# Two quads of attention loaded during the projection, round 0 after 20 units of the second quad, shift rows on ScalarE's queue

**Profiler page.** The page is one execution under the profiler, slowest core; times in us unless marked ns, Lnnn a source line. Parts: engine busy times, 40 slices in busy tenths (PEclk is TensorE's granted clock), DMA queues, the critical chain, the costliest instruction groups (busy, mean ns, idle before and its releaser), DMA issues.

```text
span 2904.5 us, 51247 instructions
## 1 busy us (share of the span) xinstructions
PE 2714.1 (93%) x19008; PEld 1946.3 (67%) x19008; DVE 2286.4 (79%) x4927; ACT 1462.0 (50%) x2532; POOL 749.8 (26%) x850
## 2 busy tenths in 40 slices
PE   7978999999999999476999999999999998999998
PEld 4642333333333332244899999999999997999997
DVE  8977888889889895276888888888888884666664
ACT  4541777777777777354222222232222224666664
POOL 4540222222121222264322232223222230111111
PEclk9985999999999999787999999999999999999999
DMA  6877454646455551474444445444344446666653
GB/s 209 272 243 101 75 102 85 111 82 106 87 100 94 94 99 30 138 245 135 90 102 102 102 106 131 105 106 106 96 101 107 123 116 231 205 228 206 226 207 109
DMA packets 349745, 385.94 MB, mean 133 GB/s; under 512 B 18868, under 2 KB 299832, under 8 KB 339000
## 3 DMA queue, kind: packets, MB, share of 16 engines
q1 hardware_dynamic: 349496, 382.67, 51.0%
HBM read 221.91 MB, written 159.91 MB: 131 GB/s over the span
## 4 chain that ended last, share of the span: by engine, by line
PE 50%; DVE 1%; issue 1%; POOL 0%; DMA 0%; ACT 0%; SPq 0%; DVEq 0%; POOLq 0%
PE disp_ring L1280 16%; PE disp_slots_ps L1293 15%; PE disp_slots_ps L1636 8%; PE disp_slots_ps L1638 4%; PE disp_ring L1307 4%; PE disp_slots_ps L1623 2%; PE disp_ring L1623 2%; DMA comb_y_raw<-y 0%; DVE disp_probs L1202 0%; DVE disp_batch_max L1196 0%; DVE disp_total L1213 0%; DVE disp_step_max L1204 0%; POOL comb_h L1522 0%; DVE disp_y_sb L1145 0%; DVE comb_y_both L1536 0%
## 5 line engine op out<-in xcount | busy, mean ns | idle before, releaser
L609 ACT ACTIVATE att_probs<-att_col_ps 128x512 f32<-128x512 f32 (+3 forms) x1536 | 662.1, 495 | 264.3 <-PE att_col_ps L739 246.1
L1280 PE MATMUL disp_ring<-moe_phi,moe_xfT 128*128 128x128 f32 x4096 | 483.6, 277 | 12.0 <-ACT disp_kept L1248 7.2
L1268 POOL TENSOR_TENSOR disp_probs<-disp_probs,disp_inverse 128x1024 f32<-128x1024 f32 x128 | 301.6, 2356 | 739.7 <-DVE disp_inverse L1218 739.7
L1253 ACT ACTIVATE disp_probs<-disp_probs 128x1024 f32<-128x1024 f32 x128 | 135.3, 1057 | 700.7 <-DVE disp_probs L1202 700.7
L1280 PEld LDWEIGHTS disp_ring<-moe_phi,moe_xfT 128*128 128x128 f32 x4096 | 472.7, 194 | 13.0 <-ACT disp_kept L1248 7.7
L1293 PE MATMUL disp_slots_ps<-disp_probs,moe_xf 128*128 128x128 f32 x4096 | 478.3, 275 | 2.7 <-POOL disp_probs L1268 2.7
L1293 PEld LDWEIGHTS disp_slots_ps<-disp_probs,moe_xf 128*128 128x128 f32 x4096 | 469.9, 192 | 4.7 <-POOL disp_probs L1268 3.1
L718 PE MATMUL att_row_ps<-att_k,att_q 96*128 96x512 bf16 (+3 forms) x1536 | 428.2, 339 | 42.1 <-DMA att_k<-parts 25.4
L739 PE MATMUL att_col_ps<-att_q,att_k 99*128 99x512 bf16 (+3 forms) x1536 | 438.5, 332 | 18.3 <-ACT att_probs L609 17.7
L739 PEld LDWEIGHTS att_col_ps<-att_q,att_k 99*128 99x128 bf16 x1536 | 147.2, 97 | 382.4 <-issue 179.7
L1636 PE MATMUL disp_slots_ps<-comb_y_both,comb_hi 128*128 128x512 f32 x1024 | 375.3, 407 | 8.8 <-DVE comb_lo L1561 4.6
(11 more groups left out here) (120 smaller groups left out, 3381.5 us busy)
## 6 DMA issues: line engine op xcount, KB each, us to landing
logits<-disp_kept SPq DMA_DIRECT2D x128, 512.0 KB, 5.3
comb_rows<-logits SPq DMA_DIRECT2D x64, 1024.0 KB, 5.5
parts<-qkv_parts SPq DMA_DIRECT2D x64, 384.0 KB, 2.8
att_q<-parts SPq DMA_DIRECT2D x192, 128.0 KB, 5.0
att_k<-parts SPq DMA_DIRECT2D x192, 128.0 KB, 7.4
v_ones<-qkv_v_ones SPq DMA_DIRECT2D x16, 1024.0 KB, 5.7
att_v<-v_ones SPq DMA_DIRECT2D x32, 512.0 KB, 9.7
att_T<-att_o_sb SPq DMA_DIRECT2D x32, 512.0 KB, 3.1
```

Source lines behind the costliest of these rows:

```text
L609: ins = act.activation(probs[i][:, h, 0:width], col_ps[slot][:, 0:width], ACT.Exp, scale=float(HD) ** -0.5)
L1268: pool.tensor_tensor(probs[t % NPROB][:, :, :], probs[t % NPROB][:, :, :], inverse[t % 2][:, :].unsqueeze(1).to_broadcast([P, B, P]), ALU. ...
L1280: ins = pe.matmul(ring[slot][:, b, :], xfT[:, e, b * S + t * P:b * S + (t + 1) * P], phi_sb[:, e, bass.ds(c * P, P)], start=(e == 0), stop ...
```

**Timings so far.**

| | us |
|---|---|
| time, median of 3 (2903.94 to 2912.99) | 2907.22 |
| the profiled execution: its time | 2906.19 |
| its span | 2904.5 |
| TensorE busy | 2714.1 |
| VectorE busy | 2286.4 |
| ScalarE busy | 1462.0 |
| GpSimd busy | 749.8 |

**Task.**

```python
def heads(x):
    return x.reshape(batch, seq, H, HD).transpose(0, 2, 1, 3)   # batch 8, seq 1024, H 16, HD 16
qkv = _layernorm(x) @ W_packed + b_packed
q, k, v = jnp.split(qkv, 3, axis=-1)
scores = jnp.einsum('bhqd,bhkd->bhqk', heads(q), heads(k)) / math.sqrt(HD)
probs = jax.nn.softmax(jnp.where(causal, scores, -jnp.inf), axis=-1)
attn = jnp.einsum('bhqk,bhkd->bhqd', probs, heads(v))
```

**Modification.** A class `Heads` now owns the buffers of the quads and the semaphores of their loads, and is placed around both stages. ScalarE issues the 26 transfers of quads 0 and 1 within `project_qkv`, two for each unit from unit 3. GpSimd fills the rows of ones in the k buffers during units 2 to 5, where VectorE and ScalarE did it at the start of attention. Before round 0, 48 + 20 row units run in place of 96; rounds then take up to 56 row units each until the order is two quads ahead again. The row units of a quad begin with the seventh tile of queries and not the eighth, and the maxima are turned behind unit 4 and not 12. The transfer of the shift rows is issued by ScalarE between its exponentials.

```diff
+    def load(self, eng, g, b, transfers=range(TRANSFERS)):
+        ...
+                eng.dma_start(rows[i * HD:(i + 1) * HD, :, :], src.rearrange("(h r) n -> r h n", r=HD)).then_inc(self.loaded[g], 16)
+            else:
+                eng.dma_start(self.v_ones[g][:, :, :], self.v[b, :, :, g * self.VW:(g + 1) * self.VW]).then_inc(self.v_loaded[g], 16)
+    def ones(self, pool, g):
+        pool.memset(self.k_rows[g][SCORE_ROWS:P, :, :].rearrange("p h n -> p (h n)").bitcast(F32), self.TWO_ONES).then_inc(self.ones_ready, 1)
...
@@ project_qkv, gpsimd
+                    if 2 <= u < 2 + NQUAD:
+                        pool.wait_ge(part2_ready, ONE + QKT * u + QKT)
+                        heads.ones(pool, u - 2)
+                        pool.wait_ge(heads.ones_ready, ONE + u - 1)
@@ project_qkv, scalar
+                    if u == EARLY:
+                        for i in range(2):
+                            act.wait_ge(parts_stored[i], ONE + 16 * QKT)
+                            act.wait_ge(v_stored[i], ONE + 16)
+                    for n in range(2 * (u - EARLY), 2 * (u - EARLY) + 2):
+                        if 0 <= n < 2 * heads.TRANSFERS:
+                            heads.load(act, n // heads.TRANSFERS, 0, [n % heads.TRANSFERS])
+                EARLY = 3
@@ attend
-        for qt in reversed(range(QT)):
+        for qt in (QT - 2, QT - 1, *reversed(range(QT - 2))):
...
-        TURN_AT = 12
+        TURN_AT = 4
...
+        START, CATCH_UP = 20, 56
...
+            done, out = NU + START, []
+            for q in range(B * NQUAD):
+                until = min(done + CATCH_UP, NU * (q + 3), NU * B * NQUAD)
...
+        TURNED_BY = [1 + next((n for n in range(NB) if PACE[q][n * QUAD + QUAD - 1] > NU * (q + 2) + TURN_AT), 0) for q in range(B * NQUAD)]
@@ attend, sync
-                for g in range(3):
-                    load(g, g, 0, used=False)
-                load_shift(0, 0)
+                heads.load(sp, 2, 0)
...
-                    if not (b == B - 1 and g == NQUAD - 1):
-                        load_shift(q + 1, (g + 1) % NQUAD)
@@ attend, scalar
-                act.wait_ge(ones_ready, ONE + 3)
-                for g in range(1, NQUAD):
-                    act.activation(ones_rows(g), ones_rows(0), ACT.Copy).then_inc(ones_copied, 1)
+                def load_shift(q, g):
+                    act.wait_ge(row_used[0], ONE + turn_use(q) + 1)
+                    act.dma_start(q_rows[g][SCORE_ROWS:SCORE_ROWS + SHIFT_ROWS, :, :],
+                                 shift_T[:, :]).then_inc(shift_loaded[g], 16)
...
+                        if n == TURNED_BY[q] and q < B * NQUAD - 1:
+                            load_shift(q + 1, (g + 1) % NQUAD)
@@ attend, tensor
-                for g in range(2):
-                    pe.wait_ge(loaded[g], ONE + 16 * 12)
-                    rows_until(g, g, 0, NU)
+                rows_until(0, NU + START)
```

More of the change, by code:

```diff
@@ L11 @@
 from math import prod
+from itertools import accumulate
 import concourse.bass as bass
@@ L165, in is_unit, with __init__, project_qkv @@
     return not isinstance(u, int) or 0 <= u < units
-def project_qkv(nc, x, w_packed, b_packed, ident, parts_out, v_out):
+class Heads:
+    TWO_ONES = 1 + 0x3F80 / 2 ** 23
+    def __init__(self, place, parts, v):
+        B, _, KT, VCOLS = v.shape
+        self.parts, self.v, self.S, self.VW = parts, v, KT * P, VCOLS // NQUAD
+        self.q_rows = [place.sb(f"q{g}", [P, QUAD, self.S], BF16) for g in range(NQUAD)]
+        self.k_rows = [place.sb(f"k{g}", [P, QUAD, self.S], BF16) for g in range(NQUAD)]
+        self.v_ones = [place.sb(f"v{g}", [P, KT, self.VW]) for g in range(NQUAD)]
+        self.loaded, self.v_loaded = place.sems("loaded", NQUAD), place.sems("v_loaded", NQUAD)
+        self.ones_ready = place.sem("ones_ready")
+    TRANSFERS = len(Q_PART) + len(K_PART) + 1
+    def load(self, eng, g, b, transfers=range(TRANSFERS)):
+        tokens = slice(b * self.S, (b + 1) * self.S)
+        for n in transfers:
+            if n < len(Q_PART) + len(K_PART):
+                of_q = n < len(Q_PART)
+                rows, i = (self.q_rows[g], n) if of_q else (self.k_rows[g], n - len(Q_PART))
+                base = (0 if of_q else HEADS * HD) + g * QUAD * HD
+                src = self.parts[(Q_PART if of_q else K_PART)[i], base:base + QUAD * HD, tokens]
+                eng.dma_start(rows[i * HD:(i + 1) * HD, :, :], src.rearrange("(h r) n -> r h n", r=HD)).then_inc(self.loaded[g], 16)
[3 more added lines that the diff above has]
+        pool.memset(self.k_rows[g][SCORE_ROWS:P, :, :].rearrange("p h n -> p (h n)").bitcast(F32), self.TWO_ONES).then_inc(self.ones_ready, 1)
+def project_qkv(nc, x, w_packed, b_packed, ident, parts_out, v_out, heads):
     B, S, E = x.shape
@@ L354, in body @@
                         turned_away(u + 1, (j + 1) % 2)
+                    if u == EARLY:
[6 more added lines that the diff above has]
+                EARLY = 3
+                assert 2 * (UNITS - EARLY) >= 2 * heads.TRANSFERS
                 rounds(act, body, UNITS, NBUF)
@@ L393, in _, with attend @@
                 rounds(pe, body, UNITS, NBUF)
-def attend(nc, parts_in, v_in, identb, mask, out_T, inverse_out):
-    B, _, KT, _ = v_in.shape
+def attend(nc, heads, identb, mask, out_T, inverse_out):
+    B, _, KT, _ = heads.v.shape
     S = KT * P
     HPAD = 2 * HD
-    VW = QUAD * HPAD
+    q_rows, k_rows, v_ones, loaded, v_loaded = heads.q_rows, heads.k_rows, heads.v_ones, heads.loaded, heads.v_loaded
     with Place(nc, "att") as place:
         sb, ps, sem, sems = place.sb, place.ps, place.sem, place.sems
-        q_rows = [sb(f"q{g}", [P, QUAD, S], BF16) for g in range(NQUAD)]
-        k_rows = [sb(f"k{g}", [P, QUAD, S], BF16) for g in range(NQUAD)]
-        v_ones = [sb(f"v{g}", [P, KT, VW]) for g in range(NQUAD)]
         wide_mask = sb("wide_mask", [P, S], BF16)
@@ L424, in attend @@
         o_ps = ps("o_ps", [P, HALF])
-        loaded = sems("loaded", NQUAD)
-        v_loaded = sems("v_loaded", NQUAD)
         shift_loaded = sems("shift_loaded", NQUAD)
-        ones_ready, ones_copied, gate_open = sem("ones_ready"), sem("ones_copied"), sem("gate_open")
+        mask_ready, gate_open = sem("mask_ready"), sem("gate_open")
         row_ready, row_used = sems("row_ready", NROW), sems("row_used", NROW)
@@ L484, in paced_rows @@
             columns = [width + 32 for _, _, _, width in units]
-            out = [sum(1 for n in range(NU) if sum(columns[:n]) + columns[n] / 2 <= sum(columns) * m / at) for m in marks]
-            out[-1] = NU
+            ends = list(accumulate(columns * B * NQUAD))
+            middle = lambda n: ends[n] - columns[n % NU] / 2
+            done, out = NU + START, []
+            for q in range(B * NQUAD):
+                until = min(done + CATCH_UP, NU * (q + 3), NU * B * NQUAD)
+                first, last = ends[done - 1], ends[until - 1]
+                out.append([done + sum(1 for n in range(done, until) if middle(n) - first <= (last - first) * m / at) for m in marks])
+                out[-1][-1] = until
+                done = until
+            assert done == NU * B * NQUAD
             return out
@@ L511, in quad_loop @@
                     body(b, g, b < B - 1 or g < NQUAD - 2, b < B - 1 or g < NQUAD - 3)
-        TWO_ONES = 1 + 0x3F80 / 2 ** 23
-        def ones_rows(g):
-            return k_rows[g][SCORE_ROWS:P, :, :].rearrange("p h n -> p (h n)").bitcast(F32)
+        PACE = paced_rows()
+        TURNED_BY = [1 + next((n for n in range(NB) if PACE[q][n * QUAD + QUAD - 1] > NU * (q + 2) + TURN_AT), 0) for q in range(B * NQUAD)]
+        assert max(TURNED_BY) <= NB - PV_LAG
         place.start_sems()
@@ L523, in _, with load @@
             def _(sp):
[L524 to L541, removed]
+                def load(q, g, b):
+                    sp.wait_ge(probs_used[NPROB - 1], ONE + BLKS * (q - 3))
+                    heads.load(sp, g, b)
                 def store(q, g, b):
@@ L578, in _ @@
             def _(pool):
-                pool.memset(wide_mask[:, 0:S - P], 0.0).then_inc(ones_ready, 1)
-                pool.tensor_copy(wide_mask[:, S - P:S], mask[:, :]).then_inc(ones_ready, 1)
+                pool.memset(wide_mask[:, 0:S - P], 0.0).then_inc(mask_ready, 1)
+                pool.tensor_copy(wide_mask[:, S - P:S], mask[:, :]).then_inc(mask_ready, 1)
                 pool.memset(gate[:, :], 0.0).then_inc(gate_open, 1)
@@ L617, in evacuate @@
                     act.activation(o_sb[:, 1 - n, :], o_ps[:, :], ACT.Copy).then_inc(o_out, 1)
-                act.wait_ge(ones_ready, ONE + 3)
-                for g in range(1, NQUAD):
-                    act.activation(ones_rows(g), ones_rows(0), ACT.Copy).then_inc(ones_copied, 1)
+                def load_shift(q, g):
+                    act.wait_ge(row_used[0], ONE + turn_use(q) + 1)
+                    act.dma_start(q_rows[g][SCORE_ROWS:SCORE_ROWS + SHIFT_ROWS, :, :],
```

(37 more changed lines are left out.)

**Predicted.** VectorE was taken to bound the row units before the first scores, TensorE the steady part, with VectorE close behind. Together 29 us removed, 15 us given back, net 14 us, gave 2893 us, with 2877 to 2908 as the range.

**After the run.** The edit hardly moved the run time (-0.27%).

| | before | after |
|---|---|---|
| median of 17 runs each (lowest to highest), us | 2910.50 (2902.74 to 2915.09) | 2900.82 (2897.34 to 2909.02) |
| the profiled execution: its time, us | 2906.19 | 2900.08 |

The ratio after / before is 0.9973, with a 95% interval of 0.9964 to 0.9981. The kernel became faster by 9.7 us in the medians, by 0.27% in the ratio (0.19 to 0.36%).

What follows compares the result with a forecast made beforehand.

Steps and rivals of the forecast that it cites:

- The first row matmul comes 15 us sooner, less 3 us for transfers that meet a busy projection and 1 us for one more block: Attention's opening: quad 0 already loaded, first row matmul 15 us sooner; loads during the projection cost 3 us, one more block 1.
- 28 row units fewer ahead of round 0 are worth 14 us: Ahead of the first scores: 28 of 96 row units leave the start, worth 14 us since 48 took 24 us.
- They are given back in rounds 0 to 3 at 7 us, with 2 us for shift rows turned late: Quads 0 to 3: 28 units return, up to 8 more each, costing 7 us; round 1's late-turned shift rows cost 2 us.
- ScalarE waits in order and issues a transfer in each of 31 rounds, 2 us: Attention rounds: ScalarE's wait for the turned row and its transfer issue cost 2 us, mostly hidden by gaps and three score banks.
- The strongest other way, a stall of ScalarE that passes to TensorE in every round, 2916 us: Rival: 0.7 us times 31 rounds, projection stores held up 8 us more, 2916 us; no own chance, 0.17 for slower overall.

**Why the prediction was wrong.**

The forecast was 2893 us, 14 us less than the 2907.22 us that were known for the kernel before. The changed kernel came to 2900.82 us, and the kernel before, over 17 runs, to 2910.50. The gain was 9.7 us in the medians and 10.0 us at the end of attention. The direction was right and the gain was put too high, by about 4 us; another 3.3 us of the distance to 2893 come from the start value. (A row unit, below, is one matmul of TensorE and one reduction of VectorE on one block of scores; a round works through one quad of four heads; the turn is TensorE's transposition of a quad's row maxima, from which the shift rows are then loaded.) **The main cause of the measured outcome: loading two quads during the projection is the whole gain. Alone (with the rows of ones filled by GpSimd), and with everything else as before, it ended attention 10.0 us sooner than before, at the same time as the full change, and took 2898.05 us against 2910.40 for the kernel before beside it. The other half of the change, starting round 0 after 68 row units and not 96, moved the first scores forward and then gave nearly all of it back: without it the stretch from the first row matmul to the end of attention took 962.5 us, with it 961.7 us.** The step of the prediction that failed is the price of the 28 row units that come back in rounds 0 to 3: 7 us forecast, about 10 measured (what the late place of these rounds costs is in it), with 2.4 us more through ScalarE's queue.

- *The first row matmul comes 15 us sooner, less 3 us for transfers that meet a busy projection and 1 us for one more block* (11 net): right. It came 12.0 us sooner, at 211.2 us and not 223.2: 14.4 us had passed between the opening of the attention block and that matmul, and the block opens 2.2 us later now (211.0 against 208.8 us). In the six other kernels with the same early loads it came between 211.6 and 213.0 us. The DMA engines went from 0.86 to 0.99 busy in one stretch of the projection, and VectorE stayed at 19.4 of 20 us. The median landing of the projection's q and k stores went from 2.8 to 4.2 us (60 to 200 us). The Trainium skill, DMA: Bandwidth & Descriptors, "Queues, rings and completion order", says that each DMA engine takes turns between the queues that have work for it, a packet at a time; the longer landings beside a second queue agree with it, and no run here isolates it.
- *28 row units fewer ahead of round 0 are worth 14 us*: nearly. They took 12.7 us (48.7 us from first row matmul to first scores before, 36.0 after).
- *They are given back in rounds 0 to 3 at 7 us, with 2 us for shift rows turned late*: this is the step that failed. Those rounds gave back 12.4 us. With the shift rows back on SyncE's queue they gave back 10.0, so 2.4 us are the late turn felt through ScalarE's queue, about the 2 us forecast, and the term that was mis-sized is the 7 us for the units. It rested on VectorE's idle time, 12 us in 104, as room in which extra units are nearly free. It was not room. A round before lasted 28.5 us with VectorE busy for 25.3, so idle for 3.2; round 1 after, with 56 units, lasted 31.8 us with VectorE busy for 28.7, so idle for 3.1. VectorE's work rose by 3.4 us, the round by 3.3, and the idle time stayed. Seen from TensorE, the 0.2 us of work for each unit were right (29.6 us busy and not 27.75, for 8 units); what was missing is 1.4 us more of idle time in the round, which the trace puts down to waits for VectorE's reductions to free a bank (1.5 us in round 1, none before). With the same catching up moved to rounds 8 to 11, and the shift rows on SyncE's queue, the 28 units cost 11.3 us, 0.40 us each, so the price does not come from the start of attention. Ahead of round 0 they had cost 0.45 us each (12.7 / 28). Why VectorE's idle time stays was not tested; the trace shows it as short waits for row matmuls, 2.8 of the 3.1 us of round 1 in four waits.
- *ScalarE waits in order and issues a transfer in each of 31 rounds, 2 us*: the sum is about right (3.4 us lost in rounds 4 to 29, 1.1 us regained in round 30), but by luck, as neither part is ScalarE's. With the shift rows back on SyncE's queue the rounds kept their 28.62 us; with the old order of row units and the old turn as well, and all 96 row units first, they had 28.50. So ScalarE's queue costs nothing measurable in a normal round. The 1.1 us of round 30 are clock: it lasted 26.66 us at a granted clock of 1.00 and 27.8 us at 0.94, and of the four kernels with the shift rows on ScalarE's queue two had the one and two the other. Why the clock held in some kernels and not in others is open. Where the queue costs is a round in which the turn comes late: 0.9 us in round 0 and 1.5 us in rounds 1 to 3 of the changed kernel went away with SyncE's queue.
- *The strongest other way, a stall of ScalarE that passes to TensorE in every round, 2916 us*: not in this kernel, but the mechanism is real. (By the prediction's own terms this way adds up to about 2921 us and not 2916: 0.7 times 31 in place of 2 us, and 8 us more.) With the lag of 28 units held for eight rounds, rounds of 48 units lasted 30.3 to 33.2 us with the shift rows on ScalarE's queue, and that kernel took 2923.38 us; with them on SyncE's queue the rounds lasted 29.0 to 29.8 us and the kernel took 2899.24 us (one run each). Catching up by 2 units a round in place of 8 prolonged the lateness to 14 rounds and took 2908.61 us. The Trainium skill, DMA: Bandwidth & Descriptors, "Anatomy of one DMA — SWDGE (gpsimd) path", has DMA engines never waiting on semaphores: the wait happens on the sequencer that issues. The trace agrees: in a round of the kernel that held the lag ScalarE waited 0.7 us for the copy of the turned row, then issued for 0.73 us, and its exponentials paused for 1.51 us in all.

Added up: 12.0 + 12.7 - 12.4 - 3.4 + 1.1 = 10.0 us, against 11 + 14 - 9 - 2 = 14 us forecast.

**What to carry to other kernels.**

Work that is put off from the start of a pipeline to its rounds is free only if the rounds have idle time that it can take. Here the idle time of an engine busy for 89% of the time, in short waits on a neighbour, was not such room: compare a round with the extra work to one without, and see whether the idle time or the round's length gave way. When a transfer depends on a result that may come late, its issue on an engine with work of its own holds that work up; on the queue of SyncE, which computes nothing, the same wait cost less here (29.1 us and not 30.3 for a late round). When parts of a change are made together, time the simplest part alone: here it had all of the gain.

**What the runs showed of the hardware that was not expected.**

A short stop of TensorE can cost more in clock than in waiting, and does not always do so. In the kernel that held the lag, a wait of 1.36 us in a stretch with TensorE busy for 2.31 of 4 us was followed by a stretch at a granted clock of 0.50, and that round took 33.2 us. The round before it had a wait of 1.38 us in the same place, with TensorE busy for 2.24 of 4 us, kept a clock of 1.00 and took 30.3 us:

```profile
335.70:339.70 4.00, 2.24 (x23) 0.75 (x23) 2.43 (x8) 2.58 (x9) 1.32 (x5) 1.00 0.03 6
```

So the clock was worth 2.9 us there. Of the seven lagging rounds three lost clock and four did not.

The same shows in round 30, which has the same 147 matmuls in all eight kernels. It lasted 26.66 us in the two kernels whose mean clock was 1.00 in it, 27.8 us in the five with 0.94, and 28.9 us in the one with 0.88. A difference of 1 to 2 us at the end of attention can therefore be clock alone, and the clock of the same round in both kernels has to be compared before a cause is sought in the code.

The issue of one transfer of 24 KB took 0.74 us of ScalarE's queue in the median of 32, and 1.35 us at most.
